# A cross-attention and mixture-of-experts layer: expert blocks in two phases, the last group's post stage beside the first

**Trace summary.** How to read it: one execution, slowest core, us unless ns; L and a number is a source line. 1 busy time by engine, 2 the same in 40 slices (tenths; PEclk the granted TensorE clock), 3 DMA queues, 4 the chain that set the end, 5 groups by cost and what they waited for, 6 DMA issues and landing times.

```text
span 417.3 us, 7525 instructions
## 1 busy us (share of the span) xinstructions
PE 346.1 (83%) x2280; PEld 236.9 (57%) x2281; DVE 211.5 (51%) x667; ACT 187.3 (45%) x346; POOL 173.8 (42%) x161
## 2 busy tenths in 40 slices
PE   2999678899986997661589999999999999999960
PEld 2856344445543344430367777777777777777750
DVE  4776636746689457578044443434444443434430
ACT  2545116787674566302144444444444444444420
POOL 2302005767575463110325545445454545454331
PEclk9699959699988559555599999999999999999996
DMA  8999401212623613537103333333333333333321
GB/s 257 379 387 387 170 2 53 76 64 78 203 75 100 231 65 108 196 116 240 52 3 55 60 63 46 59 51 51 52 51 51 51 51 53 51 60 52 53 26 13
DMA packets 35623, 43.72 MB, mean 105 GB/s; under 512 B 3248, under 2 KB 28208, under 8 KB 35600
## 3 DMA queue, kind: packets, MB, share of 16 engines
q1 hardware_dynamic: 27024, 32.58, 23.0%
q0 software_dynamic: 7488, 10.39, 15.6%
q10 hardware_dynamic: 1088, 0.46, 0.5%
HBM read 27.49 MB, written 15.93 MB: 104 GB/s over the span
## 4 chain that ended last, share of the span: by engine, by line
PE 67%; DMA 8%; DVE 7%; issue 7%; ACT 4%; POOL 3%; SPq 1%; POOLq 0%; ACTq 0%; DVEq 0%
PE ps L1289 27%; PE ps L1300 13%; PE ps L1307 5%; DMA lows<-low 4%; PE ps L1153 4%; PE ps L1117 4%; PE ps L1106 3%; ACT pT L515 3%; PE ps L1033 3%; POOL low L416 2%; PE ps L1275 2%; DMA WC<-in_WcT 2%; PE ps L1022 2%; PE ps L1067 1%; PE ps L1125 1%
## 5 line engine op out<-in xcount | busy, mean ns | idle before, releaser
L447 POOL DMA_INDIRECT out_x<-oT,idx x39 | 62.0, 1589 | 96.8 <-ACT oT L597 92.4
L416 POOL TENSOR_TENSOR low<-raw,W 128x512 bf16<-128x512 f32 x48 | 60.9, 1280 | 78.2 <-ACT W L494 66.4
L1289 PE MATMUL ps<-W,kb 128*128 x312 | 83.6, 411 | 1.2 <-DVE kb L953 1.2
L1289 PEld LDWEIGHTS ps<-W,kb 128*128 128x128 f32 x312 | 57.4, 191 | 13.1 <-issue 1.5
L959 DVE TENSOR_TENSOR uT<-uT,ps 128x512 f32<-128x512 f32 x39 | 26.8, 688 | 69.6 <-ACT uT L603 69.6
L603 ACT ACTIVATE uT<-ps 128x512 f32<-128x512 f32 x39 | 23.3, 598 | 85.6 <-PE ps L1289 85.6
L963 DVE TENSOR_TENSOR kb<-ps,mT 128x512 fp32r<-128x512 f32 x39 | 27.0, 692 | 49.1 <-ACT mT L609 49.1
L450 POOL DMA_INDIRECT xr<-rows,idx x39 | 38.8, 994 | 23.5 <-DVE idx L948 12.0
L1289 PE MATMUL ps<-W1lo,oh 128*128 x156 | 40.8, 385 | 0.0
L716 DVE TENSOR_REDUCE mx<-ps 128x8 f32<-128x616 f32 x32 | 25.5, 796 | 26.3 <-PE ps L1067 26.2
L515 ACT ACTIVATE pT<-ps 77x2048 f32<-77x2048 f32 x16 | 30.0, 1872 | 8.6 <-PE ps L1106 8.5
(11 more groups left out here) (178 smaller groups left out, 529.2 us busy)
## 6 DMA issues: line engine op xcount, KB each, us to landing
raw<-in_w SPq DMA_DIRECT2D x8, 1536.0 KB, 17.5
lows<-low SPq DMA_DIRECT2D x48, 128.0 KB, 1.7
W1lo<-lows SPq DMA_DIRECT2D x8, 512.0 KB, 6.2
rows<-xr SPq DMA_DIRECT2D x4, 528.0 KB, 3.3
X<-in_x SPq DMA_DIRECT2D x4, 512.0 KB, 7.1
out_x<-X SPq DMA_DIRECT2D x4, 512.0 KB, 4.9
X<-lows SPq DMA_DIRECT2D x8, 256.0 KB, 3.8
xr<-rows,idx POOLq DMA_INDIRECT x39, 2.8
```

What stands on the lines that cost most here:

```text
L416: pool.tensor_tensor(low[:, n % LR, :], raw[:, n + 2, :], W[:, n, :].bitcast(F32), ALU.subtract).then_inc(low_ok, 1)
L447: pool.indirect_dma_start(out=out, out_offset=at_rows(c), in_=ob[:, c % GR, :], in_offset=None, compute_op=ALU.add).then_inc(sc_out, 16)
L1289: mm = pe.matmul(ps[:, f, :], part[:, c * P:(c + 1) * P], chunk(wts, e * per + (2 * c + f)), start=(k == 0 and c == 0), stop=(k == 2 and c ...
```

**Starting point.**

- device time, three runs: 420.15, 422.08 (median), 424.24 us
- the profiled execution: 419.3 us, its span 417.3 us
- PE busy: 346.1 us, 83% of the span
- weight loads (PEld, beside PE): 236.9 us, 57%
- DVE, ACT, POOL busy: 211.5 us (51%), 187.3 us (45%), 173.8 us (42%)
- DMA: 43.72 MB, 105 GB/s over the span

**Reference program.**

```python
x = x + xattn(layernorm(x), ctx)          # x: (2, 1024, 256), ctx: (2, 77, 256)
x = x + ffn(layernorm(x))
# xattn: qp = q @ Wq.T; for each query the best key by qp . kv is picked; the picked
#   rows go through Wkv (16 wide keys and values), 16 heads attend to them, then Wc
# ffn: 8 experts, the best 2 of each token by softmax(x @ router.T):
gating = x @ router_w.T;  probs = softmax(gating);  topk_w, sel = top_k(probs, 2)
h = einsum('td,eid->tei', x, w1)           # w1: (8, 1024, 256)
y = h[..., 512:] * silu(h[..., :512])
out = einsum('tei,ehi,te->th', y, w2, combine)   # w2: (8, 256, 512)
```

**Modification.** The number of blocks stays 39. The 1024 tokens of groups 0 and 1 hold 2048 pairs; over 8 experts at least `EARLY` = 9 blocks of 128 are full, whatever the routing. Those 9 are planned as soon as group 1 is counted (`plan_early`, in `u` = 3), and run first; the other 30 (`LATE`) are planned later (`plan_used`, `plan_late`). Group 3's post stage (`combine`, `residual`, `choose`, `x2_normal`) and the routing of groups 2 and 3 go into the first three passes of the expert loop, which are written out (`OPEN` = 3). Group 2's post stage and group 1's routing stay in `u` = 3, group 1's routing some slots earlier. SP's order changes with it; the low halves of w2 go to another place (`pT`), in two parts, that wait for the last attention sums and are needed only from `outer(0)`; gathered rows, results and some copies get memory of their own. POOL's split of a chunk becomes four instructions of 128 columns, and `low` has three buffers.

```diff
+EARLY = 2 * 2 * QW // P - E + 1
+LATE = BLK - EARLY
+OPEN = 3
-LR = 2
+LR = 3
+TABLE_AT = (7, 7, 6, 5)
+HEADS_AT = ((5, 5), (5, 5), (5, 5), (5, 7))
+WC_AT = ((5, 5, 5, 5), (5, 5, 5, 5), (5, 5, 5, 5), (5, 7, 5, 7))
...
@@ SP
+            def outer_lows(g):
+                sp.wait_ge(pv_mm, NH * STEPS - 1 + g)
+                for e in range(g * E // 2, (g + 1) * E // 2):
...
+            keep_lows(high_before(2, SLOTS - 1), high_before(3, 3))
+            keep_rows(1)
+            keep_lows(high_before(3, 3), NC)
+            keep_residual(2)
+            inner_lows(2)
+            outer_lows(0)
+            inner_lows(3)
+            outer_lows(1)
+            keep_rows(2)
+            keep_residual(3)
+            keep_rows(3)
@@ POOL
-                    pool.tensor_tensor(low[:, n % LR, :], raw[:, n + 2, :], W[:, n, :].bitcast(F32), ALU.subtract
-                                       ).then_inc(low_ok, 1)
+                    for h in range(4):
+                        part = slice(h * P, (h + 1) * P)
+                        op = pool.tensor_tensor(low[:, n % LR, part], raw[:, n + 2, part], W[:, n, part].bitcast(F32),
+                                                ALU.subtract)
+                    op.then_inc(low_ok, 1)
...
             pool.wait_ge(idx_ok, 1)
-            pool.wait_ge(rows_out, 16 * (NH + 2))
-            pool.wait_ge(x2_out, 16 * NH)
+            pool.wait_ge(xn2_ok, 2 * HT)
+            pool.wait_ge(x2_out, 16 * 2)
+            pool.wait_ge(rows_out, 16 * (2 + 2))
...
+                    if c == EARLY:
+                        pool.wait_ge(x2_out, 16 * NH)
...
+                if b == EARLY:
+                    pool.wait_ge(idx_ok, 2)
+                    pool.wait_ge(rows_out, 16 * (NH + 2))
...
+                if b == GR:
+                    deviations(NH - 1)
@@ ACT, in the expert blocks
                     act.copy(y_hi, ps[:, 3, :]).then_inc(yh_ok, 1)
+                    if first and j == 0:
+                        x2_normal(2, range(HT))
+                    if first and j == 3:
+                        weights(3)
+                        x2_normal(3, (0, 1))
...
             rows_in(0)
+            heads_turned(3, 0)
+            heads_turned(3, 1)
             step(0, True, False)
+            x2_normal(3, (2, 3))
@@ DVE
+            def plan_early():
+                dve.wait_ge(tot_mm, 1)
+                dve.wait_ge(x2_out, 16)
+                dve.wait_ge(xn2_ok, HT)
+                link(dve.scalar_tensor_tensor(ce, ps[:, 6, 456:456 + E].unsqueeze(2).broadcast_to([P, E, T]), 1.0 - P,
...
+                dve.tensor_scalar(pickb[:, 0:EARLY], colb[:, 0:EARLY], iota_p[:, 0:1], None, ALU.is_equal).then_inc(pickb_ok, 1)
+            def rows_early():
+                dve.wait_ge(idx_mm, 1)
+                dve.tensor_scalar(idx[:, 0:EARLY], ps[:, 7, 456:456 + EARLY], -1.0, None, ALU.add).then_inc(idx_ok, 1)
...
+                    if u == 3 and k == 0:
+                        places(1)
+                    if u == 3 and k == 1:
+                        scaled(1)
+                        hots(1, 0, 8)
+                    if u == 3 and k == 2:
+                        residual(2, 0)
+                        table(1)
+                    if u == 3 and k == 3:
+                        residual(2, 1)
+                        residual(2, 2)
+                        weighed(1)
+                    if u == 3 and k == 4:
+                        residual(2, 3)
+                        plan_early()
+                    if u == 3 and k == 5:
+                        choose(2)
+                    if u == 3 and k == 6:
+                        rows_early()
+                        scaled(2)
+                    if u == 3 and k == 7:
+                        places(2)
+                        plan_used()
...
+            normalise(3, 3)
             rows_low(0)
+            weighed(2)
+            hots(2, 0, 8)
+            for b in range(OPEN * GR):
+                gated(b)
+                if b == 0:
+                    residual(3, 0)
+                rows_low(b + 1)
+                if b == 0:
+                    residual(3, 1)
+                y_lows(b)
+                if b == 0:
+                    residual(3, 2)
+                    residual(3, 3)
+                if b == 1:
+                    table(2)
+                    choose(3)
+                if b == 2:
+                    scaled(3)
+                    places(3)
+                if b == 3:
+                    hots(3, 0, 8)
+                if b == 4:
+                    weighed(3)
+                    plan_late()
+                if b == 5:
+                    table(3)
+                if b == 6:
+                    rows_late()
@@ PE
+                    if u == 3 and k == 0:
+                        ranks(1)
+                        totals(0)
...
+                    if u == 3 and k == 2:
+                        place(1)
+                        combine(2, 0)
+                    if u == 3 and k == 3:
+                        combine(2, 1)
+                        combine(2, 2)
+                    if u == 3 and k == 4:
+                        combine(2, 3)
+                    if u == 3 and k == 5:
+                        tokens(0)
+                    if u == 3 and k == 6:
+                        ranks(2)
...
+                    if first and j == 0:
+                        combine(3, 0)
+                        combine(3, 1)
+                    if first and j == 1:
+                        pe.wait_ge(low2_in, 16 * E)
...
+            def aside(b):                 # called after turn_y(b)
+                if b == 0:
+                    combine(3, 2)
+                    combine(3, 3)
+                if b == 1:
+                    place(2)
+                if b == 2:
+                    ranks(3)
+                    totals(1)
+                if b == 4:
+                    place(3)
+                if b == 6:
+                    tokens(1)
+            turn_sums(3, 3)
             turn_rows(0, 16)
+            turn_heads(3, 0)
+            turn_heads(3, 1)
+            pe.wait_ge(hi_ok, NC)
+            pe.wait_ge(low1_in, 16 * E)
+            pe.wait_ge(eb_ok, 1)
             inner(0, expert(0))
```

More of the change, by code:

```diff
@@ L162, in build @@
         end = sb("end", [P, E])
+        full = sb("full", [P, E])
+        used = sb("used", [P, E])
+        du = sb("du", [P, E])
         pickb = sb("pickb", [P, BLK], F16)
@@ L217, in build @@
         low_out = [sem(f"low_out{i}") for i in range(LR)]
-        low_in = sem("low_in")
+        low1_in = sem("low1_in")
+        low2_in = sem("low2_in")
         iotas = sem("iotas")
@@ L289, in build @@
         rt_l = sem("rt_l")
+        plan = sem("plan")
         pickb_ok = sem("pickb_ok")
@@ L415, in splits, with deviations @@
                         pool.wait_ge(low_out[n % LR], 16 * (n // LR))
-                    pool.tensor_tensor(low[:, n % LR, :], raw[:, n + 2, :], W[:, n, :].bitcast(F32), ALU.subtract
-                                       ).then_inc(low_ok, 1)
[L419 to L424, removed]
+                    for h in range(4):
[3 more added lines that the diff above has]
+                    op.then_inc(low_ok, 1)
+            def deviations(v):
                 pool.wait_ge(v2_ok, v + 1)
@@ L879, in _, with link, wide_e, find_blocks @@
                 maxima(1, k)
-            for u in range(NH + 1):
+            planned = [0]
+            def link(ins):
+                planned[0] += 1
+                ins.then_inc(plan, 1)
+                dve.wait_ge(plan, planned[0])
+            def wide_e(a, n):
+                return a.unsqueeze(1).broadcast_to([P, n, E])
+            def find_blocks(ends, n):
+                link(dve.tensor_tensor(ebc[:, 0:n], blk_f[:, 0:n].unsqueeze(2).broadcast_to([P, n, E]), wide_e(ends[:], n),
+                                       ALU.is_ge))
+                link(dve.tensor_reduce(ebf[:, 0:n], ebc[:, 0:n], AX.X, ALU.add))
@@ L881, in _, with rows_late @@
+            def rows_late():
+                dve.wait_ge(idx_mm, 2)
+                link(dve.tensor_copy(tokp, ps[:, 7, 456:456 + LATE]))
+                link(dve.tensor_scalar(idf, tokp, 0.0, spare[:, 0:1], ALU.is_equal, ALU.mult))
+                dve.scalar_tensor_tensor(idx[:, EARLY:BLK], tokp, -1.0, idf, ALU.add, ALU.add).then_inc(idx_ok, 1)
+            for u in range(NH):
                 for k in range(SLOTS):
@@ L947, in _ @@
-            link(dve.tensor_scalar(idf, tokp, 0.0, spare[:, 0:1], ALU.is_equal, ALU.mult))
-            dve.scalar_tensor_tensor(idx[:], tokp, -1.0, idf, ALU.add, ALU.add).then_inc(idx_ok, 1)
+                    if u == 2 and k == 1:
+                        places(0)
+                    if u == 2 and k == 2:
+                        scaled(0)
+                        hots(0, 0, 2)
+                    if u == 2 and k == 3:
+                        hots(0, 2, 4)
+                    if u == 2 and k == 5:
+                        weighed(0)
```

(22 more changed lines are left out.)

307 lines of the change are left out of this document (155 added, 152 removed).

**Estimate beforehand.** Expert blocks were taken as bound by PE, the stretch before them by latency. First `inner` 25.1 us earlier less 10.2 paid by the blocks gives 14.9; from the median 422.1 that makes 407 us, range 395 to 416.

**Effect.** Change in run time: -4.3%.

The changed kernel takes 403.97 us (median of 4 runs, 403.12 to 405.27), the kernel before 422.62 beside it: ratio 0.957, 95% interval [0.951, 0.962]. In them the kernel before ran down to 413.24 and 413.70 us, in the first never under 420.15: the gain shows in all three, but its 4.3% stands on the first alone. Runs of one kernel spread by up to 4% here, and a ratio is made from each kernel's runs near its fastest, so it need not be the ratio of the medians. The forecast was 407, range 395 to 416.

What follows compares the result with a forecast made beforehand.

Steps and rivals of the forecast that it cites:

- E0: End of `turn_sums(2,3)`, the point the prediction counts from; put at 142 us, between 140 and 143.
- T0: End of the token lookup `tokens(0)`; put at E0 + 24 = 166 us, E0 + 20 with full clock and no meeting.
- T0 to the first `inner`: Last stretch before the expert blocks; 13 us, set by SP's queue of low halves, so first `inner` at 179, 25 us earlier.
- the blocks: Cost to the expert blocks of the work put beside them; together 10.2 us, between 6 and 14.
- The engines' chain: Last scores, normalisation, first gather and turned rows, from T0 to first `inner`; T0 + 10.5, up to 12.5 with full DMA queues.
- Blocks 0 to 2: First expert blocks; four `combine` at b = 0 cost 3.3 us, at b = 1 and 2 `place(2)` 0.6, `ranks(3)` and totals 0.4.
- Block 3 to 4: ACT's exponential between two silus, with two table loads and four normalisations, delays silu by 2.7 us; one-hot rows lie inside it.
- Block 4 to 5: `weighed(3)` and `plan_late` on DVE, about 0.7 + 4.1 us, come 3.0 us over the slot, `place(3)` included.
- The second: Rival: low halves last by far, from POOL falling behind or transfers nearer 190 GB/s; first `inner` 185 to 188, 413 to 416; chance 0.13.
- The third: Rival: PE's clock drops in the blocks, up to 4.3 us each; chance 0.07 for no difference, 0.05 for slower.
- The fourth: Rival: first gather waits for group 2 or 3, start stays near 204, some 424 us; shares in the 0.07.
- Parts at nothing: POOL's split in four parts was put at no effect on the time; a chunk takes 1.3 to 1.9 us.

Runs made afterwards that it cites:

- `w1_first`: Changed kernel with w1's low halves of experts 4 and 5 sent as soon as stored, those of 6 and 7 ahead of w2's; 401.56 us, 0.961.
- `tokens_later`: Changed kernel with the token lookup `tokens(0)` moved behind the last scores and turned sums; 411.1 us, 0.984 of the kernel before.
- `both`: Changed kernel with the edits of `w1_first` and `tokens_later` together; 400.96 us, 0.957 of the kernel before.
- `gather_first`: `both`, and SP also waits for the first gather before it sends w2's low halves; 398.70 us, 0.956 of the kernel before.
- `no_exp`: Changed kernel with a copy in place of group 3's exponential on ACT, so no table is loaded twice (wrong gates); 414.85 us, one run.

**Why the prediction was right, step by step.**

**The sum closes.** First `inner` 22.0 us earlier, up to `turn_y(6)` 44.66 us behind it instead of 36.25, 8.4 given back: 13.6 of the 13.8 us. The prediction had 25.1 less 10.2. That it came so near is in part luck: E0 lay 3.3 us earlier than put down, E0 to T0 took 1.6 more, T0 to the first `inner` 4.8 more, and the blocks cost 1.6 less. In the six traces with the same code up to there E0 lies between 136.3 and 144.5, so an early E0 is nothing that the prediction can claim.

**E0 and T0**: 138.72 for 142, and 164.3 for 166; E0 to T0 took 25.6 for 24. One-hot rows and meetings with POOL took 6.2 us, the very sum of 3.2 and 3. `place(1)` began 9.7 us after E0, 0.8 later than put down, and the plan took 4.15 us (159.84 to 163.99) for 2.9: POOL's last splits ran beside it, and an operation over 128 x 9 took 0.45 (162.70). The new wait at `tokens(0)` is 3.92 us on `pickb`. A chunk in parts takes POOL 1.70 us, inside 1.3 to 1.9.

**From T0 to the first `inner`: the step that failed in size**, 17.8 us for 13. That SP's low halves come last was right, and `w1_first`, `tokens_later` and `both` show it. The term was "3.7 million bytes at 326 GB/s"; the trace has 17.0 us at 310 GB/s, 5.3 million bytes. What was left out is w2's second half (1.05 million) and four gathers of 128 rows (0.54 million, from 528 KB for a group of 512 rows): I let the half "hide behind `inner(0)`", but it was issued from 172.5 on while w1's last part was still moving, and the engines ran empty only at 182.1. In all eight traces with this order of SP's queue the first `inner` starts within a microsecond of that; in `both`, where w1's halves go first, it starts with the engines full (share 1.07 from 173.0 to 174.0). That w2's second half held up w1's last is inferred from this and from the bytes; no run moved it alone. The same crowd stretched the gather to 7.47 us, outside the 3.5 to 5.5 of the prediction. The engines' chain without the queue's wait is T0 + 12.8 in `w1_first`, with a gather of 6.66, just above the upper end put down (12.5). (The 10.3 of `gather_first` does not compare: there the last scores and turned sums lie ahead of T0.) The Trainium skill ("DMA: Bandwidth & Descriptors", section "Queues, rings and completion order") says that each DMA engine takes packets from its queues in turn; the gather's 7.47 beside a share of 1.00, against a median of 2.9, fits this, without showing the turns themselves.

**The blocks**: 8.4 for 10.0 up to here. Blocks 0 to 2 cost 2.7 for 3.3 in `combine` and 0.6 for 1.0 in the rest. Block 3 to 4 cost 2.05 for 2.7. Its step was a longer one in the kernel before, where a pass of the hardware loop ends (5.43 us against 4.87 in the step two later):

```profile
230.65 0.65 PE L1307 MATMUL ps<-ident,uT 128*128 128x128 f32 x4 [0.39 <-issue]
```

The written-out passes save that 0.56, which the prediction left at nothing; against a steady step the stall costs 2.6 of the 2.7 put down. It is ACT's two loads, as said, which answer to the earlier trace rows:

```profile
207.83 1.28 ACT L566 ACT_TABLE_LOAD   x1
209.12 0.23 ACT L566 ACTIVATE ex<-lm 128x32 f32<-128x32 f32 x1
209.26 2.06 ACT L598 ACTIVATE xr<-X,nm,rs 128x256 f32<-128x256 f32 x4
211.34 1.28 ACT L644 ACT_TABLE_LOAD   x1
```

A load is 1.28 us, as in the row before, and PE's stall 2.35. By the 2.7 us of the Trainium skill ("ScalarE: Activation LUTs", section "Table sets: the hidden batching unit") the stall would have been 5.2, an estimate (2.35 and twice the 1.42 between 2.7 and 1.28); the trace does not agree. Block 4 to 5 cost 2.99 for 3.0, `weighed` and `plan_late` on DVE, which answers to the earlier trace rows:

```profile
216.33 0.18 DVE L838 TENSOR_REDUCE sme<-ex 128x4 f32<-128x32 f32 x1
...
220.95 0.24 DVE L1001 TENSOR_SCALAR pickb<-X,iota_p 128x30 f16<-128x30 f32 x1
221.10 0.68 DVE L1070 TENSOR_TENSOR uT<-uT,ps 128x512 f32<-128x512 f32 x1
```

L1070, which `turn_y(5)` waits for, stands right behind `pickb`.

**The rivals.** The second was nearer than its chance of 0.13 says: with E0 at 142, as put down, the first `inner` would have stood at 185.4, where it begins. Its two mechanisms are not what happened, though: POOL waited 1.7 us for stores in the whole kernel, and the rate was 310 GB/s; it was the volume. The third, the low clock (1.2 GHz), came once, after the stall at 214 (mean 0.79 in 214 to 222, `place` 1.06 and `inner` 3.26), and cost nothing there: with it PE waits 0.74 at `turn_y(5)`, without it 2.23 (`both`), and the step is 7.8 either way, because DVE's plan ends it. Where no such chain stands behind, as in `no_exp` and `gather_first`, the same dip costs 1.6 us of the next step. PE's timeline in `gather_first`, after a stall of 2.24:

```profile
213.55 3.53 PE L1455 MATMUL ps<-W,kb 128*128 x8
```

The fourth did not come: the first gather was issued at 168.41.

**Parts at nothing**: no run of this kernel tells them from nothing. What the prediction said of DVE holds: the one-hot rows took 6.2 us with parts, and 7.3 or 3.2 with the whole split. It left out POOL's last three chunks, which take 1.4 us longer in parts. In the kernel before, parts and third buffer together were worth 1%.

**What to carry to other kernels.**

Count every transfer in flight when the awaited one lands, not those ahead of it in the queue: what is issued behind it, and on another queue, shares the engines (here 5.3 million bytes moved where 3.7 were counted; for the transfer behind it on the same queue this is inferred). Work put beside dense blocks costs the excess of one engine over its slot in that block, and moving a part to the next block pays only while that block's slot has room. A stall that is taken away is worth nothing if the chain behind it ends at the same time.

**What the runs showed of the hardware.**

A stall of PE of 2.2 to 2.4 us amid dense blocks was followed in 8 of the 13 such places of these traces by `inner` at 3.1 to 3.6 us instead of 2.1, the low level of the clock (1.2 GHz: granted 0.50 from 215 to 217 us in the changed kernel); behind the stalls of 0.7 to 1.4 us at these places, by none. A one-hot row on DVE (128x128) that meets POOL's 512-column split for its whole length took 1.26 to 1.33 us, one that meets 128-column parts 0.49, one that meets nothing 0.24 to 0.31.
